# Experts' activations kept in the PSUM bank of their tile, and two routing operations of the sixth step issued later

## The chip, the cores and the metric

One core of a Trainium2 chip runs the whole program. The metric is the device time of one execution in microseconds (us). Of the kernel before, three timed runs gave 265.44, 258.33 and 261.19 us, with a median of 261.19 us; the profiled execution took 257.1 us.

## The reference

The input is x (16 sequences of 128 tokens, width 128), a context of the same shape and a mask. Two residual blocks follow each other, all in float32:

```
x = x + tanh(g_xattn) * attention(layernorm(x), ctx, ctx, mask)     # 16 heads of 8, projections 128 x 128
x = x + tanh(g_ffn)   * experts(layernorm(x))
experts(x):  scores = softmax(x @ gate_w.T)            # 8 experts
             idx = top 2 of (scores + gate_b); rw = scores at idx, 0 elsewhere
             h  = silu((x @ w1 + b1) * (x @ w3 + b3))  # per expert, hidden width 176
             y  = sum over experts of rw * (h @ w2 + b2), plus one shared expert, unweighted
```

Every expert is computed for every token; the routing weight multiplies the activations.

## The kernel before

**Two stages.** The first stage is attention, in steps j = -4 to 7 (`FIRST_STEP` to `LAST_STEP`), where a step works on several pairs of sequences at different depths of a pipeline. The second stage is the experts. The hidden rows of the nine experts (8 x 176 routed, 176 shared) are stacked into 1584 rows and cut into 13 tiles of 128 rows (`TILES`); the tokens are cut into 4 chunks of 512 (`CHUNKS`). So there are 52 tiles of 128 x 512, numbered n = 0 to 51; tile n has m = n % 13. Tile m = 12 is a short one: 48 rows and the bias rows, with a single group of three products. Tiles 0 and 1 are started inside the last attention step.

**One tile.** In the order in which its data flows, with the line of each operation:
- TensorE `layer1(n)`: three matmuls into the tile's z3 bank and then three into its z1 bank (L1226, L1227, L1228; the short tile L1220 to L1222). There are three banks of each kind (`Z_RING` = 3), taken in turn: the tensors score_banks, bank (qk_bank and in_bank) and prob_banks.
- ScalarE `copy_z3(n)` (L670, short tile L667): z3 bank plus bias into SBUF (z3, a view of the tile named stack).
- VectorE `gate(n)` (L931): (z1 bank + bias) x z3, one operand in PSUM and one in SBUF, written to z in SBUF (also a view of stack).
- ScalarE `silu(n)` (L736): z to act, a ring of three SBUF buffers; the short tile's goes to act_last in SBUF.
- VectorE `weigh(n)` (L1004): act times the routing weights of weight_rows, both in SBUF, into hid (a view of xin, two buffers). For tile m = 11, which is all shared expert, it is a copy (L1001).
- ScalarE `cut_hi(n)` (L741): the rounded high part hid_hi. GpSimd (POOL) `cut_hidden(n)` (L557): the low part hid_lo = hid - hid_hi. For the last two tiles VectorE does it (`late_lo`, L1009).
- TensorE `layer2(n)`: three matmuls (L1288, L1289, L1294), the last of which needs hid_lo. They are issued four tiles later (`LAG` = 4), behind `layer1(n + 4)`.

**Order of the work.** Each engine executes its instructions in the order in which they are written out. In an iteration of the experts' loop ScalarE does copy_z3(n), silu(n-1), cut_hi(n-2); VectorE does gate(n), weigh(n-1); POOL does cut_hidden(n-2); TensorE does layer1(n), layer2(n-4). A function `behind_attention(n)` on each engine slips the rest of attention, the second normalisation and the routing of later tokens in between: VectorE's routing of the last eight sequences, `route(2, ...)`, is issued in fours ahead of gate at n = 15 to 19. At the ends of chunks come copy_y (L746), transposes turn_y (L1300) and the sum finish (L1015).

**What holds a buffer.** `layer1(n)` writes z3 bank after the copy of tile n-3 (`s_z3_sb`), and z1 bank after gate(n-3) (`s_z`). `silu(n)` waits until weigh(n-3) has read the act buffer (`s_hid`). `weigh(n)` waits until the low part of tile n-2 is cut.

**Routing.** `route(group, first, last)` issues operations first to last of 23 small chained VectorE operations (0 to 22) on 128 x 32 or 128 x 64 elements; each waits for the one before. Operations 7 and 13 are L897, 8 and 14 are L899. In step j = 6 VectorE's order is: divide(10), row_max(14, 0), operations 8 to 14 of group 0, residual(4) (L852), row_max(14, 1) (L825), cut_max(14) (L834), divide(11) (L842, L845), operations 15 to 22, row_max(15, 0) (L825). TensorE's turn_xn2(3) (L1181) waits until residual(4) has read the bank that it writes. POOL cuts the weights (L497) and the normalised tokens (L492) in the same step.

Of the kernel before, what the change touches and what calls it, by code (L numbers as in the profile page):

```python
# [13 lines left out]
P = 128  # L14
# [8 lines left out]
TILES = -(-ROWS // P)  # L23
BIAS_ROW = 64
CHUNK = 512
# [17 lines left out]
Z_RING = 3  # L43
# [12 lines left out]
def build(nc, xc, mk, wqkvo, cols, rows, gate_w, ident, experts, expert_cols, out):  # L56
# [5 lines left out]
    with ExitStack() as ctx:  # L62
        def sb(name, shape, dt=F32):
            return ctx.enter_context(nc.sbuf_tensor(name, shape, dt))

        def sem(name):
            return ctx.enter_context(nc.semaphore(name))
# [9 lines left out]
        z1_bank = [score_banks[:, 0, :], qk_bank[:, :], prob_banks[:, 0, :]]  # L77
        z3_bank = [score_banks[:, 1, :], in_bank[:, :], prob_banks[:, 1, :]]
# [68 lines left out]
        z3 = stack[:, 0].rearrange("p w i t -> p (w i t)").bitcast(F32).rearrange("p (k t) -> p k t", t=CHUNK)  # L147
        z = stack[:, 2].rearrange("p w i t -> p (w i t)").bitcast(F32).rearrange("p (k t) -> p k t", t=CHUNK)
        hid = xin[:].rearrange("p k i c -> p k (i c)")
        act = sb("act", [P, Z_RING, CHUNK])  # L150
        act_last = sb("act_last", [P, CHUNK])
        hid_hi = sb("hid_hi", [P, HID_RING, CHUNK], F32R)
        hid_lo = sb("hid_lo", [P, HID_RING, CHUNK], F32R)
# [77 lines left out]
        s_z1 = sem("s_z1")  # L231
        s_z3 = sem("s_z3")
        s_z3_sb = sem("s_z3_sb")
        s_z = sem("s_z")
        s_act = sem("s_act")
        s_hid = sem("s_hid")
# [12 lines left out]
        def need(eng, s, value):  # L249
            if value > 0:  # L250
                eng.wait_ge(s, value)
# [8 lines left out]
        def pair_exists(k):  # L260
            return 0 <= k < PAIRS

        def batch_exists(b):
            return 0 <= b < B

        def tile_of(n):
            return divmod(n, TILES)
# [18 lines left out]
            return 16 * (k // 2 + 1) + (16 if k % 2 == 0 else 0)  # L286

        def act_of(n):
            return act_last[:] if n % TILES == TILES - 1 else act[:, n % Z_RING]

        def qk_of(k, w):

# [285 lines left out]
        def _(act_e):  # L578
# [152 lines left out]

            def silu(n):
                act_e.wait_ge(s_z, n + 1)
                need(act_e, s_hid, n - Z_RING + 1)
                k = REST if n % TILES == TILES - 1 else P
                act_e.activation(act_of(n)[0:k], z[0:k, n % Z_RING], ACT.Silu).then_inc(s_act, 1)  # L736

# [42 lines left out]
        def _(dve):  # L780
            def pad_k(n):
                for a in (32, 96):
                    dve.memset(stack[a:a + 32, n, 1].rearrange("p h t -> p (h t)").bitcast(F32), BF16_ONES)\
                        .then_inc(s_pad_k, 1)
# [11 lines left out]
            def add_of_mask(k):  # L796
                dve.wait_ge(s_mk[k % 2], 16 * (k // 2 + 1))
                need(dve, s_shifted, 4 * (k - MASK_RING + 1))
                need(dve, s_swap[k % MASK_RING], 32 * (k // MASK_RING))
                dve.tensor_scalar(mask_add[:, k % MASK_RING], mask_in[:, k % 2], 0.0, MASKED,  # L800
                                  ALU.is_equal, ALU.mult).then_inc(s_mask, 1)
# [19 lines left out]
            def row_max(b, h):  # L821
                dve.wait_ge(s_score, 2 * b + h + 1)
                if h == 0:
                    need(dve, s_c_t, b - 1)
                dve.tensor_reduce(neg_max[:, b % 2, :, 0, G * h:G * h + G],  # L825
                                  score_banks[:, :, :].rearrange("p g (h k) -> p g h k", h=G), AX.X, ALU.max,
                                  negate=True).then_inc(s_max, 1)
# [9 lines left out]
            def divide(b):  # L837
                dve.wait_ge(s_value_t, b + 1)

                t = value_bank[:, 2 * P:4 * P].rearrange("p (h g c) -> p g h c", g=2, c=16)  # L840
                r = recip[:].rearrange("p (g h c) -> p g h c", g=2, c=1)
                dve.reciprocal(r, t[:, :, :, DK:DK + 1]).then_inc(s_recip, 1)  # L842
                dve.wait_ge(s_recip, b + 1)
                need(dve, s_attn_t, b // 2 - 1)
                dve.tensor_tensor(attn[:, b % 4].rearrange("p (g h d) -> p g h d", g=2, d=DK), t[:, :, :, 0:DK],  # L845
                                  r.broadcast_to([P, 2, GROUP, DK]), ALU.mult).then_inc(s_attn, 1)
# [87 lines left out]
            for j in range(FIRST_STEP, LAST_STEP + 1):  # L934
                if batch_exists(2 * j - 2):
                    divide(2 * j - 2)
                if j == FIRST_STEP:
                    pad_k(0)
                    pad_k(1)
                if j < 0 and pair_exists(j + 3):  # L940
                    add_of_mask(j + 3)
                if batch_exists(2 * j + 2):
                    row_max(2 * j + 2, 0)
                if j >= 0 and pair_exists(j + 3):
                    add_of_mask(j + 3)
                if j == 5:
                    route(0, 0, 1)
                if j == 6:
                    route(0, 8, 14)
                if j == LAST_STEP:  # L950
                    route(1, 0, 1)
                if pair_exists(j - 2):
                    residual(j - 2)
                if pair_exists(j + 4):
                    stats1(j + 4)
                if j == FIRST_STEP:
                    dve.wait_ge(s_first, N_FIRST)
                if j == FIRST_STEP + 2:
                    dve.wait_ge(s_tanh, 1)
                if batch_exists(2 * j + 2):  # L960
                    row_max(2 * j + 2, 1)
                    cut_max(2 * j + 2)
                if batch_exists(2 * j - 1):
                    divide(2 * j - 1)
                if j < -1 and pair_exists(j + 3):
                    cut_qk1(j + 3)
                if j == FIRST_STEP + 2:
                    pad_k(2)
                    dve.memset(last_rows[:], 1.0).then_inc(s_ones, 1)
                    dve.memset(act_last[:], 0.0).then_inc(s_rest, 1)  # L970
                if j == 6:
                    route(0, 15, 22)
                if j == LAST_STEP:
                    gate(0)
                if batch_exists(2 * j + 3):
                    row_max(2 * j + 3, 0)
                if j >= -1 and pair_exists(j + 3):
                    cut_qk1(j + 3)
                if j == 5:
                    route(0, 2, 7)  # L980
                if pair_exists(j - 2):
                    stats2(j - 2)
                if batch_exists(2 * j + 3):
                    row_max(2 * j + 3, 1)
                    cut_max(2 * j + 3)
# [63 lines left out]
        def _(pe):  # L1049
# [134 lines left out]
            def route(k):  # L1184
                pe.wait_ge(s_xn2_t_sb, k + 1)
                for i in range(2):
                    mm = pe.matmul(out_bank[:, i * E:(i + 1) * E], xn2_t[:, i * P:(i + 1) * P], gate_sb[:],
                                   start=True, stop=True)
                mm.then_inc(s_logit, 1)
# [9 lines left out]
            def layer1(n):  # L1199
                c, m = tile_of(n)  # L1200
                cols_m, tok = slice(m * P, (m + 1) * P), slice(c * CHUNK, (c + 1) * CHUNK)
                k = n % Z_RING
                if m == 0:
                    pe.wait_ge(s_xlo, 2 * c + 2)
                if c == 0:

                    pe.wait_ge(s_wlo, -(-(m + 1) * P // WSLICE))
                if n == 0:
                    pe.wait_ge(s_max, 2 * B)
                if n == 1:  # L1210
                    pe.wait_ge(s_weight_sb, 1)
                    pe.wait_ge(s_rest1, 2 * PAIRS)
                    pe.wait_ge(s_c_t_sb, B)
                    pe.wait_ge(s_v_sb, B)
                if n == 2:
                    pe.wait_ge(s_exp, 2 * B)
                if m == TILES - 1:
                    pe.wait_ge(s_z, n - Z_RING + 1)
                    w, o, done = 0, z1_bank[k], s_z3
                    pe.matmul(o, we_hi[:, w, cols_m], x_hi[:, tok], start=True, stop=False)  # L1220
                    pe.matmul(o, we_hi[:, w, cols_m], x_lo[:, tok], start=False, stop=False)
                    pe.matmul(o, we_lo[:, w, cols_m], x_hi[:, tok], start=False, stop=True).then_inc(done, 1)  # L1222
                    return
                for w, o, done, read in ((1, z3_bank[k], s_z3, s_z3_sb), (0, z1_bank[k], s_z1, s_z)):
                    need(pe, read, n - Z_RING + 1)
                    pe.matmul(o, we_hi[:, w, cols_m], x_hi[:, tok], start=True, stop=False)  # L1226
                    pe.matmul(o, we_hi[:, w, cols_m], x_lo[:, tok], start=False, stop=False)  # L1227
                    pe.matmul(o, we_lo[:, w, cols_m], x_hi[:, tok], start=False, stop=True).then_inc(done, 1)  # L1228
# [165 lines left out]
```

## Time and profile before

| | |
|---|---|
| median of three timed runs | 261.19 us (258.33 to 265.44) |
| profiled execution | 257.1 us |
| its span on the core | 255.3 us |
| TensorE matmul busy | 218.4 us, 86% |
| VectorE (DVE) busy | 199.6 us, 78% |
| GpSimd (POOL) busy | 171.8 us, 67% |
| ScalarE (ACT) busy | 166.8 us, 65% |
| mean granted clock | 0.978 |

The span runs from the first to the last instruction seen on the core, and the execution's time is 1.8 us more. Busy shares are averages over both stages. A matmul's duration overlaps the next one's, so the pace of TensorE is read from the distance between the starts.

### The profile page before, as it was taken

What the parts mean: (1) busy time and instruction counts of PE and PEld (TensorE: products, weight loads), DVE (VectorE), ACT (ScalarE), POOL (GpSimd) and SP (SyncE); (2) the same over time, 40 slices, a digit from 0 to 9 for tenths busy, and PEclk for the clock granted to TensorE, in tenths of its full rate; (3) what the DMA queues carried; (4) which work ended last, traced back from release to release, by engine and by line L of the source; (5) the groups of instructions that cost most, each with busy time, mean ns of one, the idle gap of its engine ahead of it and who ended that gap; (6) DMA issues with size and microseconds to landing.
All of it is one profiled execution on the core that took longest, in us unless ns stands there. A gap on an engine that the chain in (4) does not pass through costs nothing.

```text
span 255.3 us, 5814 instructions
## 1 busy us (share of the span) xinstructions
PE 218.4 (86%) x2024; PEld 153.5 (60%) x2024; DVE 199.6 (78%) x388; ACT 166.8 (65%) x317; POOL 171.8 (67%) x193
## 2 busy tenths in 40 slices
PE   0554789999999989699987999899899999999962
PEld 0232445665676656366765778676688876888631
DVE  6364857898897979973599968799988899889861
ACT  2220137776677757369786879886898877887841
POOL 5983856779999676458459797544577755775730
PEclk9999999999999999989999999999999999999985
DMA  7169666767655463202524332132372543164101
GB/s 218 55 165 267 171 194 180 228 188 215 187 149 148 140 188 84 55 2 64 111 72 113 91 108 79 44 88 94 116 153 70 140 155 103 46 145 142 43 1 42
DMA packets 28663, 30.98 MB, mean 121 GB/s; under 512 B 4345, under 2 KB 20985, under 8 KB 28633
## 3 DMA queue, kind: packets, MB, share of 16 engines
q1 hardware_dynamic: 26848, 29.60, 41.9%
q10 hardware_dynamic: 760, 0.79, 1.2%
q0 software_dynamic: 1024, 0.21, 0.5%
q8 instruction: 16, 0.26, 0.4%
q14 instruction: 15, 0.11, 0.1%
HBM read 25.07 MB, written 4.26 MB: 115 GB/s over the span
## 4 chain that ended last, share of the span: by engine, by line
PE 39%; POOL 25%; DVE 14%; issue 12%; DMA 4%; SPq 2%; POOLq 1%; ACT 1%; DVEq 0%
POOL hid_lo L557 11%; DVE neg_max L825 4%; PE bank L1294 3%; POOL xn L455 3%; PE bank L1288 3%; DVE xin L1004 3%; PE bank L1289 3%; DMA stack<-max_t 2%; PE bank L1142 2%; PE score_banks L1082 2%; POOL stack L504 2%; PE score_banks L1106 2%; DMA xin<-xc 2%; PE score_banks L1228 2%; PE score_banks L1227 2%
## 5 line engine op out<-in xcount | busy, mean ns | idle before, releaser
L557 POOL TENSOR_TENSOR hid_lo<-xin,hid_hi 128x512 fp32r<-128x512 f32 x50 | 71.5, 1436 | 37.2 <-ACT hid_hi L741 34.6
L1004 DVE SCALAR_TENSOR_TENSOR xin<-act,ecols_sb,weight_rows 128x512 f32<-128x512 f32 x44 | 51.1, 1162 | 7.7 <-POOL hid_lo L557 6.5
L825 DVE TENSOR_REDUCE neg_max<-score_banks 128x8 f32<-128x1024 f32 x32 | 39.1, 1220 | 10.4 <-PE score_banks L1106 10.0
L741 ACT ACTIVATE hid_hi<-xin 128x512 fp32r<-128x512 f32 x52 | 32.6, 627 | 15.7 <-DVE xin L1004 14.1
L610 ACT ACTIVATE probs<-prob_banks 128x1024 f32<-128x1024 f32 x32 | 32.5, 1014 | 12.8 <-PE prob_banks L1119 12.8
L504 POOL DMA_DIRECT2D stack<-max_t x32 | 19.9, 623 | 19.5 <-ACT max_t L603 19.1
L736 ACT ACTIVATE act<-stack 128x512 f32<-128x512 f32 x48 | 30.1, 627 | 2.8 <-DVE stack L931 2.5
L1294 PE MATMUL bank<-hid_lo,we_hi 128*128 128x512 f32 x52 | 22.6, 435 | 4.5 <-POOL hid_lo L557 4.0
L1288 PE MATMUL bank<-hid_hi,we_hi 128*128 128x512 f32 x52 | 21.7, 417 | 0.8 <-ACT hid_hi L741 0.7
L1289 PE MATMUL bank<-hid_hi,we_lo 128*128 128x512 f32 x52 | 20.6, 395 | 0.0
L1082 PE MATMUL score_banks<-mask_add,ident_bf 64*64 64x512 bf16 x64 | 14.3, 440 | 6.5 <-DVE neg_max L825 5.1
L1142 PE MATMUL bank<-probs,v_one 128*32 128x128 f32 x512 | 18.1, 285 | 0.6 <-issue 0.5
L1106 PEld LDWEIGHTS score_banks<-stack 48*128 48x128 bf16 x256 | 8.0, 101 | 17.7 <-issue 12.7
L1106 PE MATMUL score_banks<-stack 48*128 48x128 bf16 x256 | 14.2, 237 | 4.0 <-DMA stack<-parts_scratch 4.0
L1294 PEld LDWEIGHTS bank<-hid_lo,we_hi 128*128 128x128 f32 x52 | 10.0, 192 | 12.0 <-POOL hid_lo L557 9.3
L931 DVE SCALAR_TENSOR_TENSOR stack<-score_banks,ecols_sb,stack 128x512 f32<-128x512 f32 (+1 forms) x18 | 13.4, 745 | 4.2 <-ACT stack L670 1.6
L1142 PEld LDWEIGHTS bank<-probs,v_one 128*32 128x32 f32 x512 | 13.6, 113 | 2.4 <-issue 1.3
L931 DVE SCALAR_TENSOR_TENSOR stack<-prob_banks,ecols_sb,stack 128x512 f32<-128x512 f32 (+1 forms) x17 | 12.6, 744 | 2.3 <-issue 1.5
L486 POOL TENSOR_SCALAR xn<-x,mv,rstd 128x128 f32<-128x128 f32 x16 | 13.9, 875 | 0.7
L1082 PE MATMUL score_banks<-mask_swap,ident_bf 64*64 64x512 bf16 x64 | 14.3, 443 | 0.0
L931 DVE SCALAR_TENSOR_TENSOR stack<-bank,ecols_sb,stack 128x512 f32<-128x512 f32 (+1 forms) x17 | 12.6, 744 | 2.1 <-ACT stack L670 0.8
L1119 PE MATMUL prob_banks<-stack 51*128 51x128 bf16 x256 | 13.3, 225 | 1.1 <-DMA stack<-max_t 0.9
(151 smaller groups left out, 579.1 us busy)
## 6 DMA issues: line engine op xcount, KB each, us to landing
weight_rows<-routing_scratch SPq DMA_DIRECT2D x16, 256.0 KB, 3.3
parts_scratch<-qk_parts SPq DMA_DIRECT2D x7, 384.0 KB, 3.2
stack<-parts_scratch SPq DMA_DIRECT2D x14, 192.0 KB
we_in<-experts SPq DMA_DIRECT2D x7, 312.0 KB, 4.1
xin<-xc SPq DMA_DIRECT2D x8, 256.0 KB, 4.2
mask_in<-mk SPq DMA_DIRECT2D x8, 256.0 KB, 3.3
stack<-parts_scratch SPq DMA_DIRECT2D x14, 128.0 KB
weight_rows<-routing_scratch SPq DMA_DIRECT2D x8, 224.0 KB, 3.0
```

The source lines that it names most:

```text
L557: pool.tensor_tensor(hid_lo[:, n % HID_RING], hid[:, n % HID_SLOTS], hid_hi[:, n % HID_RING], ALU.subtract).then_inc(s_hid_lo, 1)
L610: act_e.activation(probs[:, n % PROB_RING], prob_banks[:, :, :], ACT.Exp, scale=QSCALE)\
L736: act_e.activation(act_of(n)[0:k], z[0:k, n % Z_RING], ACT.Silu).then_inc(s_act, 1)
L741: act_e.activation(hid_hi[:, n % HID_RING], hid[:, n % HID_SLOTS], ACT.Copy).then_inc(s_hid_hi, 1)
L825: dve.tensor_reduce(neg_max[:, b % 2, :, 0, G * h:G * h + G], score_banks[:, :, :].rearrange("p g (h k) -> p g h k", h=G), AX.X, ALU.max, ...
L931: dve.scalar_tensor_tensor(z[0:i, k], z1_bank[k][0:i], ecols_sb[0:i, 0, m:m + 1], z3[0:i, k], ALU.add, ALU.mult).then_inc(s_z, 1)
L1004: dve.scalar_tensor_tensor(hid[:, k], act_of(n), ecols_sb[:, 2, m:m + 1], rows_m, ALU.add, ALU.mult).then_inc(s_hid, 1)
L1082: pe.matmul(o[to:to + 64, g, :].rearrange("p (n k) -> p n k", n=G), ident_bf[a:a + 64, a:a + 64], m.rearrange("p (n k) -> p n k", n=1).bro ...
L1142: mm = pe.matmul(value_bank[32 * n:32 * n + 32, h * P:(h + 1) * P], v_one[:, b // 2 % STACK_RING, b % 2, at:at + 32], probs[:, (2 * b + h) ...
L1288: pe.matmul(y_bank[c % 2][:, :], we_hi[:, 2, cols_m], hid_hi[:, k], start=m == 0, stop=False)
L1289: pe.matmul(y_bank[c % 2][:, :], we_lo[:, 2, cols_m], hid_hi[:, k], start=False, stop=False)
L1294: pe.matmul(y_bank[c % 2][:, :], we_hi[:, 2, cols_m], hid_lo[:, k], start=False, stop=m == TILES - 1)\
```

## The change

The SBUF ring act is dropped. `silu(n)` now writes into `z1_bank[n % 3]`, over the product that gate(n) has read, and weigh(n) reads it there. The short tile keeps act_last. With that the z1 bank is free only after weigh: `layer1(n)` waits for `s_hid` where it waited for `s_z`. silu no longer waits for `s_hid`, except for the short tile, which waits for the one 13 tiles before. In step 6, operations 13 and 14 of the routing move from ahead of residual(4) to behind divide(11); no operation is added or dropped, and no DMA is touched.

```diff
-        act = sb("act", [P, Z_RING, CHUNK])
         act_last = sb("act_last", [P, CHUNK])
...
         def act_of(n):
-            return act_last[:] if n % TILES == TILES - 1 else act[:, n % Z_RING]
+            return act_last[:] if n % TILES == TILES - 1 else z1_bank[n % Z_RING]
...
             def silu(n):
                 act_e.wait_ge(s_z, n + 1)
-                need(act_e, s_hid, n - Z_RING + 1)
+                if n % TILES == TILES - 1:
+                    need(act_e, s_hid, n - TILES + 1)
...
                 if j == 6:
-                    route(0, 8, 14)
+                    route(0, 8, 12)
...
                 if j == 6:
-                    route(0, 15, 22)
+                    route(0, 13, 22)
...
                 if m == TILES - 1:
-                    pe.wait_ge(s_z, n - Z_RING + 1)
+                    pe.wait_ge(s_hid, n - Z_RING + 1)
...
-                for w, o, done, read in ((1, z3_bank[k], s_z3, s_z3_sb), (0, z1_bank[k], s_z1, s_z)):
+                for w, o, done, read in ((1, z3_bank[k], s_z3, s_z3_sb), (0, z1_bank[k], s_z1, s_hid)):
                     need(pe, read, n - Z_RING + 1)
```

## Rows read from the trace of the kernel before

**Rows 1.** Busy time by stretch: us, busy us (instructions) of each engine, granted clock, DMA.
```profile
105.30:109.40 4.10, 2.86 (x39) 1.81 (x43) 3.76 (x16) 0.89 (x3) 0.01 (x1) 0.75 0.29 78
128.00:157.00 29.00, 26.53 (x132) 20.50 (x132) 24.87 (x46) 22.89 (x46) 23.02 (x21) 1.00 0.38 102
157.00:187.00 30.00, 27.97 (x134) 20.36 (x133) 26.92 (x47) 24.35 (x41) 17.21 (x14) 1.00 0.28 84
187.00:214.60 27.60, 27.05 (x119) 21.56 (x118) 23.76 (x28) 23.09 (x41) 18.86 (x14) 1.00 0.49 122
242.40:255.30 12.90, 6.11 (x17) 3.11 (x16) 5.24 (x7) 3.97 (x7) 2.34 (x2) 0.69 0.07 22
```

**Rows 2.** Timeline of TensorE: first z1 product of tiles 27 and 28.
```profile
189.73 0.39 PE L1226 MATMUL score_banks<-x_hi,we_hi 128*128 128x512 f32 x1
191.79 0.39 PE L1226 MATMUL bank<-x_hi,we_hi 128*128 128x512 f32 x1
```

**Rows 3.** Groups of instructions, shapes apart: busy us, mean ns, idle before.
```profile
L557 POOL TENSOR_TENSOR hid_lo<-xin,hid_hi 128x512 fp32r<-128x512 f32 x50 | 71.5, 1436 | 37.2 <-ACT hid_hi L741 34.6 <-PE bank L1294 2.6
L1004 DVE SCALAR_TENSOR_TENSOR xin<-act,ecols_sb,weight_rows 128x512 f32<-128x512 f32 x44 | 51.1, 1162 | 7.7 <-POOL hid_lo L557 6.5 <-ACT act L736 1.1
L736 ACT ACTIVATE act<-stack 128x512 f32<-128x512 f32 x48 | 30.1, 627 | 2.8 <-DVE stack L931 2.5
...
L670 ACT ACTIVATE stack<-bank,ecols_sb 128x512 f32<-128x512 f32 x16 | 10.9, 681 | 0.4 <-PE bank L1228 0.3
...
L1001 DVE COPY xin<-act 128x512 f32<-128x512 f32 x4 | 1.6, 408 | 0.0
```

**Rows 4.** Single lines, weigh, gate, a routing operation: duration min/median/max in ns.
```profile
L1004 DVE SCALAR_TENSOR_TENSOR xin<-act,ecols_sb,weight_rows x44: 733/1121/1794, 128.3 to 242.2; 128x512 f32<-128x512 f32 x44
...
L931 DVE SCALAR_TENSOR_TENSOR stack<-prob_banks,ecols_sb,stack x17: 732/746/752, 129.6 to 241.0; 128x512 f32<-128x512 f32 x16, 48x512 f32<-48x512 f32 x1
...
L897 DVE TENSOR_TENSOR r_pick<-r_bias,r_max x6: 191/208/1966, 97.5 to 169.1; 128x32 f32<-128x32 f32 x4, 128x64 f32<-128x64 f32 x2
```

**Rows 5.** Timelines of POOL and VectorE, two places where they overlap.
```profile
166.60 1.31 POOL L557 TENSOR_TENSOR hid_lo<-xin,hid_hi 128x512 fp32r<-128x512 f32 x1 [1.29 <-ACT hid_hi L741]
166.68 0.74 DVE L931 SCALAR_TENSOR_TENSOR stack<-bank,ecols_sb,stack 128x512 f32<-128x512 f32 x1
...
205.67 1.30 POOL L557 TENSOR_TENSOR hid_lo<-xin,hid_hi 128x512 fp32r<-128x512 f32 x1 [1.29 <-ACT hid_hi L741]
206.11 1.41 DVE L1004 SCALAR_TENSOR_TENSOR xin<-act,ecols_sb,weight_rows 128x512 f32<-128x512 f32 x1
```

**Rows 6.** Timelines of VectorE, POOL and TensorE in step 6.
```profile
102.77 1.97 DVE L897 TENSOR_TENSOR r_pick<-r_bias,r_max 128x32 f32<-128x32 f32 x1
104.77 0.60 DVE L899 TENSOR_TENSOR r_pick<-r_pick,rows_sb 128x32 f32<-128x32 f32 x1
105.29 0.47 DVE L852 SCALAR_TENSOR_TENSOR x<-bank,tanh_g,x 128x256 f32<-128x256 f32 x1
...
103.09 1.51 POOL L497 TENSOR_TENSOR we_lo<-we_in,we_hi 128x624 fp32r<-128x624 f32 x1
...
102.17 0.71 PE L1173 MATMUL bank<-w_sb,attn_t 128*128 128x128 f32 x4
...
105.91 0.41 PE L1181 MATMUL bank<-ident_sb,xn 128*128 128x128 f32 x2 [1.55 <-DVE x L852]
```

**Rows 7.** Timeline of TensorE, early experts' stage.
```profile
139.18 0.41 PE L1181 MATMUL bank<-ident_sb,xn 128*128 128x128 f32 x2 [1.06 <-DVE x L852]
```

**Rows 8.** Timelines: first z1 product of tile 22, and weigh(19).
```profile
176.79 0.39 PE L1226 MATMUL bank<-x_hi,we_hi 128*128 128x512 f32 x1
...
178.29 1.39 DVE L1004 SCALAR_TENSOR_TENSOR xin<-act,ecols_sb,weight_rows 128x512 f32<-128x512 f32 x1
```

**Rows 9.** Timeline of TensorE, end of the span.
```profile
240.78 0.39 PE L1222 MATMUL score_banks<-x_hi,we_lo 128*128 128x512 f32 x1
249.02 0.63 PE L1294 MATMUL bank<-hid_lo,we_hi 128*128 128x512 f32 x1
```

## The prediction

> **What bounds the kernel now.** I began with the busy time by stretch and then read the starts of the matmuls. In the experts' stage TensorE sets the pace: two neighbouring tiles start their z1 product 2.06 us apart [rows 2], which is nine matmuls at 0.229 us. It is not quite full, though. Of 128 to 157 us it is busy 26.53 of 29.00, of 157 to 187 us 27.97 of 30.00, of 187 to 214.6 us 27.05 of 27.60, and at the end, from 242.4 us on, 6.11 of 12.90 [rows 1]. What makes it stop is the reach of the chain weigh, high part, low part, so next I read the groups and single lines of that chain. POOL's subtraction takes 1.44 us in the mean and waits 34.6 us for the high part; weigh takes 1.16 us in the mean [rows 3].
>
> The mean hides two kinds. A weigh takes between 0.733 and 1.794 us, while gate, of the same shape and operation, takes 0.732 to 0.752 us every time [rows 4]. The timelines say why. At 166.6 us POOL's subtraction and a gate overlap and neither is lengthened (1.31 and 0.74 us). At 205.67 us a subtraction takes 1.30 us, and the weigh that starts inside it ends 0.55 us after it, at 207.52 us, having taken 1.41 us [rows 5]. So a weigh that meets POOL is held until POOL is done. Gate has one operand in PSUM and one in SBUF; weigh has both in SBUF. That is the one difference of form that matters here, since both carry a bias column in SBUF too.
>
> The same hold shows in attention's step 6. Operation 13 takes 1.97 us beside POOL's cut of the weights, and operation 14 takes 0.60 us; residual starts behind them at 105.29 us, and TensorE has then stood 1.55 us for it [rows 6]. After that stop TensorE's granted clock is 0.75 in the mean over the next 4.1 us [rows 1].
>
> **The change part by part.**
>
> *Weigh reads PSUM.* It takes gate's form, so I price it at gate's 0.745 us where it was 1.16: 44 x 0.42 = 18 us less on VectorE, and POOL is no longer held by weigh either. Little of that is time of the kernel, because VectorE is not the bound in most of the stage. What counts is the idle time of TensorE that it removes, stretch by stretch.
> - 128 to 157 us: TensorE is idle 2.47 us [rows 1]. Held weighs, the longest of 1.79 us [rows 4], push the residual of the last pair, for which TensorE waits 1.06 us [rows 7]. Two or three of them give back over 2 us on VectorE. I take 1.8; bounds 0 and 2.5.
> - 187 us to the end of the loop: one chunk is 12 x 9 + 6 = 114 matmuls, 26.2 us at 0.229, and about 0.4 for four transposes: 26.6, against 27.6 [rows 1, 2]. That is 1.0 a chunk, and there are two such chunks. I take 1.8; bounds 0.8 and 2.2.
> - The end: the last product of layer 1 ends at 241.17 us, the last matmul of layer 2 starts at 249.02 us [rows 9]. One pass of the chain unheld is copy 0.68, gate 0.74, silu 0.63, weigh 0.75, high part 0.63 (silu's shape) and low part 0.74 (gate's shape), with about 0.35 between them: 4.5 us, so 245.7 at the earliest, 3.3 us sooner. The tiles before still share the engines, so I take 2.2; bounds 1.0 and 3.3.
>
> *The copy of tile m = 11.* It was 0.408 us [rows 3], and reads PSUM now. Bounds are 0.408 and gate's 0.745; I take 0.7, four times 0.3 us more on VectorE, hidden behind a PE pace of 2.06 us per tile against gate and weigh of 1.5. In the last chunk it is 0.3 us at most of the end, inside that bound.
>
> *Silu writes PSUM.* No row has ScalarE writing there. The nearest are 0.627 us from SBUF to SBUF and 0.681 us with a PSUM source [rows 3]. I take 0.63; the bound above is 0.68, and as nothing excludes a gain, the bound below is 0.57, the same step downward. ScalarE's three operations of a tile start 0.57, 0.52 and 0.52 us apart at the closest, estimated as their durations less the 0.1 us by which each overlaps the next: 1.6 of 2.06 us. The price falls into that slack.
>
> *The new wait: z1 bank only after weigh.* Behind it on TensorE stand the z1 products, layer2(n-4) and all later tiles; all other engines wait for those. In steady state, counted from the start of z1(n), gate(n+1) ends at 2.06 + 1.7 = 3.8 us and weigh(n) behind it at 4.6, against 3 x 2.06 = 6.2 for z1(n+3): 1.6 us to spare, 0.9 where finish (0.7) comes between. It bites where VectorE is behind, from n = 15 to 19, where four routing operations come with each tile, at 0.21 us in the median [rows 4] and some 0.25 from start to start. There weigh(19) ends at 179.68 us and the z1 product of tile 22 started at 176.79 [rows 8], 2.9 us too early for the new rule. With weigh at 0.75 VectorE needs about 1.0 + 0.66 + 0.66 = 2.3 us per tile there (it took 2.6), so most of this lead is made up, but not all: walking through tiles 16 to 21 with these durations I find new stops of 0.6, 0.2, 0.2 and 1.1 us, against some 3 us of old stops at the low part that go. I take a net gain of 0.6; bounds -1.5 and 2.0.
>
> *The two routing operations.* Without them residual can start at 102.9 us, as soon as its projection is done (102.17 + 0.71), instead of 105.29 [rows 6]: 2.4 us. They are paid later at about 0.22 each, 0.45 us ahead of row_max(15, 0), where POOL has nothing running (0.01 us busy in 105.3 to 109.4 [rows 1]); cut_max, whose operands are all in SBUF, may be held by POOL for 0.25 us. No DMA and no queue is passed. Leaves 1.7 us on VectorE, and TensorE's clock need not fall. I take 1.5; bounds 0 and 2.4, the former if DMAs or ScalarE are next.
>
> **The sum** is 1.5 + 1.8 + 0.6 + 1.8 + 2.2 = 7.9 us: a span of 247.4 for 255.3, an execution of 249.2 for the profiled 257.1. The median of the timed runs stands 4.1 above the profiled execution; against it the sum gives 253.3. I forecast 253.
>
> **A rule weighed against a row.** Gate with its PSUM operand has a median of 0.746 us, and the quickest weigh from SBUF 0.733 [rows 4]: 0.01 us apart. The Trainium skill (Perfetto Trace Analysis, section Optimizing Scalar/DVE Operations) puts VectorE's access to PSUM at some 125 ns and to SBUF at some 60, which speaks against reading activations from PSUM. By that rule each weigh would cost 0.065 us more, of which five in the routing tiles and three at the end lie on the path: the sum would be 7.4. I go by the row.
>
> **The rivals.**
> 1. *The new wait takes back part* (0.20). TensorE becomes bound to weigh wherever VectorE is late. For it: the 2.9 us at tile 22 [rows 8]. Against: VectorE's own work shrinks at the same place. Then 157 to 187 us gives -1.5 instead of 0.6, and 128 to 157 us half, 0.9: gain 4.9, so 256.3.
> 2. *Slower: weigh stays held* (0.07). If the hold came from POOL's reading and any SBUF operand of weigh (weight_rows stays one), weigh would stay at 1.16 us while the new wait counts. It decides when weigh's mean stays above about 1.1 us. The price is 2.9 us at tile 22, and 0.8 in each of two later chunks (in one, weigh ended at 207.52 [rows 5], 0.8 after the product that would now wait for it), 4.5 in all, less 1.5 for the routing: +3.0, so 264.2. Silu at 0.68 and the copies could take it over 2%. Against: gate keeps its time through every overlap [rows 4, 5].
> 3. *The gains don't reach the end* (0.13): the stops move to the next engine (ScalarE's exp table in routing, POOL, whose 1.3 us stay) and only the end and the routing count, 2 to 3.7 us: 258.5.
>
> **How the numbers follow.** My forecast has 0.60, with its own range 250 to 256. The timed runs before spread over 7 us, and the terms' bounds reach from a gain of about 3 to one of 11, so the range is 247.5 to 259.5: forecast, rival 1 and most of rival 3. A measurement of this kernel can tell about 2% (5.2 us) from no change. Faster by more: nearly all of the forecast, half of rival 1, a little of 3: 0.70. Within 2%: 0.25. Slower by more: most of it rival 2 at its worst, 0.05.
>
> **What would show it.** Right: weigh at 0.75 us with hardly any spread, POOL's subtraction at 1.3; operation 13 at 0.2 us and residual near 103; chunks of 26.6 to 26.9 us; the last layer 2 matmul within 7 us of the last layer 1 product. Wrong: weigh with maxima over 1 us; z1 products (first of L1226 in a bank) that wait for weigh outside 160 to 178 us; a silu above 0.7 us; a granted clock that falls at the new stops.

## The result and the profile after

The changed kernel takes 251.06 us (median of 4 runs, 250.64 to 254.98) where the kernel before took 260.85 beside it. The ratio is 0.965, with a 95% interval of 0.956 to 0.974: faster. Forecast were 253 us and a range of 247.5 to 259.5. Timed again beside the routing alone (below), the ratio was 0.957 (0.952 to 0.962). The profiled execution has a span of 248.8 us, 6.5 less than before.

First the groups of instructions of the changed kernel, shapes apart (busy us, mean ns, idle before). Lines are one further down than before from L736 on.

```profile
L557 POOL TENSOR_TENSOR hid_lo<-xin,hid_hi 128x512 fp32r<-128x512 f32 x50 | 65.5, 1310 | 39.0 <-ACT hid_hi L742 37.9 <-PE bank L1295 1.0
...
L1005 DVE SCALAR_TENSOR_TENSOR xin<-score_banks,ecols_sb,weight_rows 128x512 f32<-128x512 f32 x15 | 11.1, 742 | 0.5 <-POOL hid_lo L557 0.4
...
L737 ACT ACTIVATE score_banks<-stack 128x512 f32<-128x512 f32 x16 | 9.5, 596 | 0.6 <-DVE stack L932 0.6
...
L1005 DVE SCALAR_TENSOR_TENSOR xin<-act_last,ecols_sb,last_rows 128x512 f32<-128x512 f32 x4 | 3.9, 974 | 1.3 <-POOL hid_lo L557 1.3
...
L1002 DVE COPY xin<-score_banks 128x512 f32<-128x512 f32 x1 | 0.7, 673 | 0.0
```

Against [rows 3]: weigh is down from 1162 to 742 ns, POOL's subtraction from 1436 to 1310, silu into PSUM takes 596 where it took 627, and the copy of tile m = 11 takes 673 for 408. Only the four short tiles, whose activations stay in SBUF (act_last), still have a mean of 974. The same view of the single line (min/median/max in ns) shows the spread that was 733 to 1794 in [rows 4]:

```profile
L1005 DVE SCALAR_TENSOR_TENSOR xin<-score_banks,ecols_sb,weight_rows x15: 734/742/752, 129.1 to 234.9; 128x512 f32<-128x512 f32 x15
...
L1005 DVE SCALAR_TENSOR_TENSOR xin<-act_last,ecols_sb,last_rows x4: 753/753/1639, 156.4 to 241.0; 128x512 f32<-128x512 f32 x4
```

Next the busy time by stretch, cut at nearly the same work as [rows 1]. Behind the length stand, as there, the busy us (and instructions) of TensorE's matmuls, TensorE's weight loads, VectorE, ScalarE and GpSimd, then the granted clock, the busy share of the DMA engines and GB/s:

```profile
127.00:153.00 26.00, 25.04 (x131) 20.05 (x130) 21.40 (x47) 21.80 (x47) 19.96 (x21) 1.00 0.35 104
153.00:185.00 32.00, 30.11 (x144) 22.51 (x143) 26.18 (x50) 27.21 (x46) 18.07 (x15) 1.00 0.36 96
185.00:211.50 26.50, 26.50 (x120) 21.70 (x119) 18.99 (x27) 22.81 (x41) 16.67 (x13) 1.00 0.48 125
```

TensorE has no idle time left in a later chunk (26.50 of 26.50), and VectorE's busy time there is 18.99 us for 23.76. In the stretch of the routing TensorE still lacks 1.89 us.

In the waits (us in total, times, longest), TensorE's for the low part were 9.3 us on the weight loads in 14 and are 1.5 in 2; in their place stand waits for weigh ahead of L1227, the z1 products:

```profile
POOL hid_lo L557 <- ACT hid_hi L742: 37.9, 43, 2.2
PEld score_banks L1227 <- DVE xin L1005: 2.1, 3, 1.2
...
PEld bank L1295 <- POOL hid_lo L557: 1.5, 2, 1.1
PEld bank L1227 <- DVE xin L1005: 1.3, 2, 1.0
PEld prob_banks L1227 <- DVE xin L1005: 0.9, 1, 0.9
```

At the end, in TensorE's timeline, the last product of layer 1 and the last of layer 2 are 6.0 us apart, where they were 8.2 in [rows 9]:

```profile
237.17 0.39 PE L1223 MATMUL score_banks<-x_hi,we_lo 128*128 128x512 f32 x1
...
243.17 0.49 PE L1295 MATMUL bank<-hid_lo,we_hi 128*128 128x512 f32 x1
```

To see where the 6.5 us came from, I compare when the same instruction starts in both timelines. "Tile n" is the first z3 product of that tile.

| from, to | before, us | changed, us | change |
|---|---|---|---|
| fourth to fifteenth sequence's max (40.5 to 100.5), untouched code | 60.04 | 62.66 | +2.6 |
| fifteenth's max (14, 0) to tile 0, with the moved routing | 16.68 | 14.77 | -1.9 |
| tile 2 to tile 13 | 28.43 | 26.06 | -2.4 |
| tile 13 to tile 26 | 32.38 | 31.92 | -0.5 |
| tile 26 to tile 39 | 27.70 | 26.61 | -1.1 |
| tile 39 to last z1 product | 25.66 | 25.23 | -0.4 |
| last z1 product to end of layer 2 | 9.32 | 6.95 | -2.4 |
| from there to the end of the span | 5.65 | 5.14 | -0.5 |

From tile 0 to tile 2 it is 8.96 us in both. The first line is chance: no instruction there differs, and the granted clock is 1.00 throughout it in both profiles. What differs most is how long TensorE waits for the transfers that put max_t into stack. In the waits of that stretch, before and changed (us in total, times, longest):

```profile
PE prob_banks L1119 <- DMA stack<-max_t: 0.9, 2, 0.6
```

```profile
PE prob_banks L1120 <- DMA stack<-max_t: 3.1, 3, 1.8
```

Over the twelve profiles of this study beside that of the kernel before, the untouched stretch took between 60.3 and 62.9 us. The profiled span thus understates the change, and the table's other lines add to 9.2 us. The medians are 9.8 us apart.

### The profile page after: what moved, and what is told of

Same layout as the page of the kernel before. It is cut to its first block, busy times and chain, and to the rows that moved or that the text cites. A ratio compares the mean times of both kernels' runs of the same rounds, so it can differ in the third digit from the quotient of the medians.

```text
span 248.8 us, 5768 instructions
## 1 busy us (share of the span) xinstructions
PE 212.9 (86%) x2024; PEld 152.5 (61%) x2024; DVE 179.6 (72%) x388; ACT 166.4 (67%) x317; POOL 163.1 (66%) x193
## 4 chain that ended last, share of the span: by engine, by line
POOL 34%; PE 20%; issue 19%; DVE 13%; DMA 9%; SPq 2%; POOLq 1%; ACT 1%; DVEq 0%
POOL hid_lo L557 21%; DMA stack<-max_t 7%; DVE neg_max L826 4%; POOL xn L455 3%; POOL stack L504 3%; PE bank L1143 2%; PE score_banks L1083 2%; DMA xin<-xc 2%; PE score_banks L1107 2%; DVE xin L1005 2%; PE prob_banks L1120 2%; PE prob_banks L1083 2%; DVE stack L784 1%; POOL xn L486 1%; POOL we_lo L497 1%
## 5 line engine op out<-in xcount | busy, mean ns | idle before, releaser
L557 POOL TENSOR_TENSOR hid_lo<-xin,hid_hi 128x512 fp32r<-128x512 f32 x50 | 65.5, 1310 | 39.0 <-ACT hid_hi L742 37.9
L610 ACT ACTIVATE probs<-prob_banks 128x1024 f32<-128x1024 f32 x32 | 32.5, 1014 | 14.2 <-PE prob_banks L1120 14.2
L1295 PE MATMUL bank<-hid_lo,we_hi 128*128 128x512 f32 x52 | 21.0, 405 | 1.2 <-POOL hid_lo L557 0.6
L1143 PE MATMUL bank<-probs,v_one 128*32 128x128 f32 x512 | 17.3, 275 | 0.6 <-issue 0.5
L1143 PEld LDWEIGHTS bank<-probs,v_one 128*32 128x32 f32 x512 | 13.1, 109 | 2.1 <-issue 1.2
L1227 PE MATMUL score_banks<-x_hi,we_hi 128*128 128x512 f32 x32 | 13.1, 408 | 0.9 <-DVE xin L1005 0.8
L670 ACT ACTIVATE stack<-score_banks,ecols_sb 128x512 f32<-128x512 f32 x16 | 10.9, 684 | 4.3 <-PE score_banks L1229 4.2
L1227 PE MATMUL bank<-x_hi,we_hi 128*128 128x512 f32 x32 | 12.9, 405 | 0.6 <-DVE xin L1005 0.6
L455 POOL TENSOR_SCALAR xn<-xin,mv,rstd 128x128 f32<-128x128 f32 x16 | 12.8, 804 | 0.9
```

Of the source, the lines that this page charges most:

```text
L557: pool.tensor_tensor(hid_lo[:, n % HID_RING], hid[:, n % HID_SLOTS], hid_hi[:, n % HID_RING], ALU.subtract).then_inc(s_hid_lo, 1)
L610: act_e.activation(probs[:, n % PROB_RING], prob_banks[:, :, :], ACT.Exp, scale=QSCALE)\
L1143: mm = pe.matmul(value_bank[32 * n:32 * n + 32, h * P:(h + 1) * P], v_one[:, b // 2 % STACK_RING, b % 2, at:at + 32], probs[:, (2 * b + h) ...
L1295: pe.matmul(y_bank[c % 2][:, :], we_hi[:, 2, cols_m], hid_lo[:, k], start=False, stop=m == TILES - 1)\
```

## The experiments

**The two halves apart.** The first experiment has the routing alone, the second the PSUM part alone.

```diff
 e1_route_only, against the kernel before
-                    route(0, 8, 14)
+                    route(0, 8, 12)
...
-                    route(0, 15, 22)
+                    route(0, 13, 22)
 e2_psum_only, against the changed kernel
-                    route(0, 8, 12)
+                    route(0, 8, 14)
...
-                    route(0, 13, 22)
+                    route(0, 15, 22)
```

> The kernel before with only the two routing operations of step 6 moved; the experts' stage is untouched. My theory: the whole 1.9 us that the changed kernel's step 6 gained on VectorE (from the max of sequence 14 to the one of sequence 15) comes from this and is kept to the end: 1.5 to 2 us faster than before, ratio 0.993, operation 13 at 0.2 us, residual(4) within 0.3 us of its projection, granted clock 1.00 behind it. Rival: the gain is swallowed in the last attention step by transfers or ScalarE: ratio 1.00 with the first experts' tile less than 0.5 us earlier against the max of sequence 14.

> The changed kernel with the two routing operations put back ahead of residual(4). My theory: the experts' stage alone gives 7 us (2.4 + 0.5 + 1.1 + 0.4 + 2.2 by stretch, and 0.6 behind the last matmul): ratio 0.972 against before, weigh 0.74 us in every instance, POOL's subtraction 1.30. Rival: the routing part carries more than 2 us of the measured 9, by TensorE's clock; then this stays above 0.978.

Measured: the routing alone 0.9973 (0.9931 to 1.0014), the PSUM part alone 0.9725 (0.9633 to 0.9818). The second is as expected, though its interval does not exclude the rival's 0.978; its experts' stage from tile 2 to the end of layer 2 takes 116.80 us where the changed kernel's takes 116.77 and the one before 123.49. The routing came out lower than expected and not clear of nothing. The timeline shows that the hold itself was gone in this profile. Here, in the changed kernel's VectorE timeline, are the operations that took 1.97 and 0.60 us in [rows 6], and the residual that stood behind them:

```profile
105.19 0.18 DVE L896 TENSOR_REDUCE r_max<-r_bias 128x4 f32<-128x32 f32 x1
105.57 0.48 DVE L853 SCALAR_TENSOR_TENSOR x<-bank,tanh_g,x 128x256 f32<-128x256 f32 x1 [0.20 <-PE bank L1174]
...
108.59 0.18 DVE L898 TENSOR_TENSOR r_pick<-r_bias,r_max 128x32 f32<-128x32 f32 x1
108.81 0.19 DVE L900 TENSOR_TENSOR r_pick<-r_pick,rows_sb 128x32 f32<-128x32 f32 x1
```

Residual now waits for its projection and for nothing else. But TensorE still stands behind this place, for row_max(15, 0), and what varies is the clock after that stop. With the routing alone it stood 1.22 us, and the granted clock was 0.74 and then 0.69 (busy time by stretch), where 1.00 is the level of 2.4 GHz and 0.50 that of 1.2:

```profile
110.00:113.00 3.00, 1.84 (x25) 1.02 (x26) 2.12 (x6) 0.15 (x1) 1.12 (x4) 0.74 0.03 4
113.00:116.00 3.00, 3.00 (x29) 1.96 (x29) 1.91 (x7) 2.41 (x4) 1.54 (x2) 0.69 0.02 5
```

The changed kernel has two profiles, its first and the one of a later timing (below). TensorE stands 1.33 us in each and is busy 1.67 of the 3 us in each; behind it the clock stayed at 1.00 in the first and was 0.50 in the second:

```profile
110.00:113.00 3.00, 1.67 (x32) 1.12 (x28) 2.46 (x10) 0.76 (x3) 1.12 (x4) 1.00 0.04 7
113.00:116.00 3.00, 3.00 (x58) 2.08 (x55) 2.28 (x7) 2.78 (x6) 2.24 (x3) 1.00 0.00 0
```

```profile
110.00:113.00 3.00, 1.67 (x34) 0.97 (x28) 2.61 (x10) 0.97 (x3) 1.20 (x3) 1.00 0.06 12
113.00:116.00 3.00, 3.00 (x30) 2.06 (x24) 2.32 (x7) 1.94 (x3) 2.37 (x4) 0.50 0.00 0
```

The kernels with the routing spread and with the products apart (below) have stops of 1.32 and 1.33 us at this place too, and the clock fell behind each.

**The routing alone, again.**

> The kernel before with only the two routing operations of step 6 moved, timed again with more rounds, since the first time (ratio 0.9973, 0.9931 to 1.0014) did not separate it from nothing. My theory, after the profiles: from the max of sequence 14 to the first experts' tile the kernels with the old order took 16.7, 16.7, 19.3 and 19.4 us, and those with the new one 14.8, 16.2, 16.2 and 16.3, so it is worth 0.5 to 2.5 us: ratio 0.990 to 0.998, below 1 with its interval. Rival: the difference of the profiles is the chance of the clock, and the edit gives nothing: ratio 0.998 to 1.002.

> The changed kernel itself, beside the routing alone on one chip, so that the part of the experts' stage can be read as the quotient of the two. My theory: 0.965 against before, and 0.970 to 0.975 against the routing alone, which is the 6.7 us between the third experts' tile and the last matmul of layer 2 in the profiles (6.72 and 6.69 us). Rival: a quotient above 0.978, by which the profiles overstate the stage.

Measured: 0.985 (0.9775 to 0.9925) for the routing alone, below the 0.990 to 0.998 that I expected, and 0.957 (0.952 to 0.962) for the changed kernel beside it. The quotient of 0.972 is as expected, and the same as the PSUM part alone gave. Over the profiles the distance from the max of the fifteenth sequence to tile 0 was 16.7, 16.7, 19.3 and 19.4 us in the old order, and 14.8, 16.2, 16.2, 16.2, 16.2 and 16.3 in the new one. So the routing gives something, but its two timings (0.7 and 3.9 us) have intervals that do not meet; I can only put it between nothing much and 4 us, with 0.4 to 4.6 us between single profiles.

**The new wait alone.** The kernel before, with act in SBUF and only TensorE's wait changed.

```diff
-                    pe.wait_ge(s_z, n - Z_RING + 1)
+                    pe.wait_ge(s_hid, n - Z_RING + 1)
...
-                for w, o, done, read in ((1, z3_bank[k], s_z3, s_z3_sb), (0, z1_bank[k], s_z1, s_z)):
+                for w, o, done, read in ((1, z3_bank[k], s_z3, s_z3_sb), (0, z1_bank[k], s_z1, s_hid)):
```

> The kernel before with act in SBUF as it was, and only TensorE's new wait: the z1 bank of tile n waits for weigh(n-3) instead of gate(n-3). This is the price of the wait where weigh is held as before. My theory: the wait alone is 2.5 to 4.5 us slower (2.9 us at tile 22, 0.5 to 0.9 in each later chunk), ratio 1.010 to 1.017, weigh unchanged at 1.1 to 1.2 us. Rival: the stops at the low part shrink by as much as the new stops cost, because TensorE waited anyway: ratio 1.000 to 1.005.

Measured: 1.0015 (0.9976 to 1.0054). My theory failed and the rival held. Weigh was as slow as before and TensorE did wait for it. Single line, waits and TensorE's timeline of this kernel:

```profile
L1004 DVE SCALAR_TENSOR_TENSOR xin<-act,ecols_sb,weight_rows x44: 735/1116/1790, 131.9 to 247.1; 128x512 f32<-128x512 f32 x44
```

```profile
PEld score_banks L1226 <- DVE xin L1004: 4.1, 5, 1.5
PEld bank L1226 <- DVE xin L1004: 3.6, 6, 1.0
PEld prob_banks L1226 <- DVE xin L1004: 2.9, 6, 1.4
PEld bank L1294 <- POOL hid_lo L557: 2.0, 3, 1.2
```

```profile
166.21 0.50 PE L1226 MATMUL bank<-x_hi,we_hi 128*128 128x512 f32 x1 [0.60 <-DVE xin L1004]
...
169.48 0.50 PE L1226 MATMUL prob_banks<-x_hi,we_hi 128*128 128x512 f32 x1 [0.92 <-DVE xin L1004]
```

Between tiles 13 and 26 the distances of the starts hold 4.7 us of such stops ahead of z1 products, and none ahead of the low part, where the kernel before had 2.6. That stretch is 1.8 us longer. From tile 26 to 39 it is 0.5 us shorter and from there to the last z1 product 0.9 longer; behind that 1.6 us come back. From tile 2 to the end of layer 2 it is 123.99 us for 123.49: +0.5. What TensorE lost in the new wait it would have lost at the low part.

**What holds weigh.** In the kernel before, POOL's subtraction is replaced by something that reads nothing.

```diff
-                pool.tensor_tensor(hid_lo[:, n % HID_RING], hid[:, n % HID_SLOTS], hid_hi[:, n % HID_RING],
-                                   ALU.subtract).then_inc(s_hid_lo, 1)
+                pool.memset(hid_lo[:, n % HID_RING].bitcast(F32), 0.0).then_inc(s_hid_lo, 1)
```

> The kernel before, where POOL's subtraction of the low part (L557) is replaced by a memset of hid_lo to zero, which reads nothing; the low part's product is thereby left out of the result. Weigh still has both operands in SBUF and still overlaps POOL. Theory A (weigh is held because both it and POOL read SBUF through one shared way): weigh falls to 0.73 to 0.76 us in all instances where it meets L557. Theory B (any POOL instruction at work holds a VectorE instruction with two SBUF operands): weigh keeps maxima over 1 us wherever it starts inside the memset.

The lines of weigh and of POOL (min/median/max in ns; from the subtraction on, lines are one up from the kernel before):

```profile
L1003 DVE SCALAR_TENSOR_TENSOR xin<-act,ecols_sb,weight_rows x44: 735/743/753, 129.8 to 234.2; 128x512 f32<-128x512 f32 x44
...
L557 POOL MEMSET hid_lo<- x50: 522/527/532, 131.3 to 236.8; 128x512 f32 x50
```

And in the timeline one of the places where weigh starts while the memset is at work:

```profile
131.30 0.53 POOL L557 MEMSET hid_lo<- 128x512 f32 x1 [1.83 <-ACT hid_hi L740]
131.75 0.74 DVE L1003 SCALAR_TENSOR_TENSOR xin<-act,ecols_sb,weight_rows 128x512 f32<-128x512 f32 x1
```

Weigh with both operands in SBUF takes 0.74 us in all 44 instances. 42 of the 48 weighs overlap a memset, though only 5 start inside one (25 started inside the subtraction in the kernel before, and each of the 25 was held), and none of them is held. Theory A holds. The memset is also another operation and a shorter one, so that it is the reading rests on this one edit. This agrees with the Trainium skill (SBUF — State Buffer, section Who interferes with whom), by which a VectorE instruction with two SBUF inputs contends with a GpSimd instruction that reads SBUF, and not with one that only writes it. The single execution took 247.12 us; its stage from tile 2 to the end of layer 2 took 112.47 us, 4.3 less than the changed kernel's, but there POOL's work is also 0.53 for 1.31 us long.

The changed kernel holds the same comparison from the other side, with POOL's subtraction as it was. Twelve of its weighs start inside a subtraction: eleven read PSUM and take 0.73 to 0.75 us, and the twelfth, a short tile's with its activations in SBUF (act_last), takes 1.64. In the timelines of POOL and VectorE, the twelfth and one of the eleven:

```profile
156.15 1.30 POOL L557 TENSOR_TENSOR hid_lo<-xin,hid_hi 128x512 fp32r<-128x512 f32 x1 [0.46 <-ACT hid_hi L742]
156.36 1.64 DVE L1005 SCALAR_TENSOR_TENSOR xin<-act_last,ecols_sb,last_rows 128x512 f32<-128x512 f32 x1
...
162.37 1.29 POOL L557 TENSOR_TENSOR hid_lo<-xin,hid_hi 128x512 fp32r<-128x512 f32 x1 [0.33 <-ACT hid_hi L742]
162.96 0.74 DVE L1005 SCALAR_TENSOR_TENSOR xin<-prob_banks,ecols_sb,weight_rows 128x512 f32<-128x512 f32 x1
```

**What is left in the stretch of the routing.** In the changed kernel TensorE stands 2.6 us ahead of z1 products between tiles 13 and 26. The view is TensorE's timeline:

```profile
160.97 0.50 PE L1227 MATMUL bank<-x_hi,we_hi 128*128 128x512 f32 x1 [0.57 <-DVE xin L1005]
...
163.75 0.50 PE L1227 MATMUL prob_banks<-x_hi,we_hi 128*128 128x512 f32 x1 [0.43 <-DVE xin L1005]
```

Two edits of the changed kernel aim at it: routing operations spread over more tiles, and other work of TensorE ahead of the wait. In the second, `layer1(n, (0,))` is the z3 products and `layer1(n, (1,))` the z1 products.

```diff
 e4_spread
-                if 15 <= n <= 19:
-                    route(2, 4 * (n - 15) + 2, 4 * (n - 15) + (6 if n == 19 else 5))
+                if 15 <= n <= 21:
+                    route(2, 3 * (n - 15) + 2, 3 * (n - 15) + 4)
 e6_apart
+APART, APART_END = 15, 23
...
+                if APART <= n < APART_END:
+                    layer1(n, (0,))
+                    layer2(n - LAG)
+                    layer1(n, (1,))
+                    behind_attention(n)
...
```

> The changed kernel with the routing of the last eight sequences (operations 2 to 22) spread over seven tiles, three at each of n = 15 to 21, instead of four or five at n = 15 to 19. In the changed kernel TensorE's z1 products wait for weigh at tiles 15 to 21, 2.6 us in all. My theory: VectorE's work per tile is the limit there; with three operations it is about 2.1 us a tile, the pace of TensorE, so 1.0 to 1.6 us are won (ratio against before 0.960 for the 0.965 of the changed kernel) and the stretch from tile 13 to tile 26 falls from 31.9 to under 30.9 us. Rival: the lag comes from ScalarE's two table loads for exp at 158 to 161 us, and only drains slower: under 0.4 us.

> The changed kernel where, for tiles 15 to 22, TensorE issues the three matmuls of layer2(n-4) between the z3 and the z1 products of tile n, so that 0.69 us of other work stands in front of the wait for weigh. My theory: it hides up to 0.69 us at each of the stops (0.28, 0.73, 0.59, 0.95 us at tiles 15, 16, 17, 21), and gives 0.5 to 1.2 us between tiles 13 and 26. Rival: weigh is on one closed loop (z1, gate, silu, weigh, z1) that VectorE's order sets, so TensorE only waits in another place: 0.2 us or less.

Measured against before: spread 0.9621 (0.9547 to 0.9695), apart 0.9635 (0.9571 to 0.9699). The intervals overlap each other and the changed kernel's. The profiles are finer: from tile 13 to tile 26 it took 30.34 us with the spread and 31.44 with the products apart, for 31.92. The spread won 1.6 us, as VectorE's work per tile would have it; the order of the products 0.5, the bottom of what I expected.

**The ten routing operations of step 6 later, and everything together.**

```diff
-                if j == 6:
-                    route(0, 13, 22)
                 if j == LAST_STEP:
                     gate(0)
                 if batch_exists(2 * j + 3):
                     row_max(2 * j + 3, 0)
+                if j == 6:
+                    route(0, 13, 22)
```

> The changed kernel with operations 13 to 22 of the routing behind row_max(15, 0) in step 6 instead of ahead of it. In the changed kernel TensorE is busy only 1.67 of the 3 us from 110 to 113, waiting for that max. My theory: the max starts 2.0 us sooner, and 0.7 to 1.5 us reach the experts' stage; its distance from the max of sequence 14 falls from 7.5 to about 5.5 us. Rival: row_max(15, 1) behind the ten operations is the next to be waited for and takes all back: the first experts' tile stands where it stood against the max of sequence 14 (14.8 us behind it).

> The changed kernel with all three edits: routing of the last group spread over seven tiles, layer2 between z3 and z1 for tiles 15 to 22, and operations 13 to 22 of step 6 behind row_max(15, 0). My theory: spread and apart work on the same stops, so together about 1.5 us, and the later routing 1 us: ratio against before 0.955 (0.950 to 0.960). Rival: no sum, at the level of the changed kernel, 0.965.

> The changed kernel with the routing of the last group spread over seven tiles and operations 13 to 22 of step 6 behind row_max(15, 0), but layer2 in its old place. With all three edits the stretch from tile 13 to tile 26 took 30.5 us, with the spread alone 30.3. My theory: once the routing is spread, TensorE's order there is worth nothing, so this is as fast as with all three: ratio 0.950 to 0.960, the stretch 30.3 us. Rival: layer2 between the products helps where the clock or an earlier start makes the stops longer: 0.5 us or more slower than with all three.

Measured: later routing 0.9624 (0.956 to 0.9689), all three edits 0.9556 (0.9503 to 0.961), spread and later routing without the products apart 0.9531 (0.9469 to 0.9593). From the fifteenth sequence's max to tile 0 the three took 15.4, 14.2 and 14.2 us. The changed kernel took 14.8 where its clock stayed up and 16.2 in its second profile. So most of the 2 us is taken back by the next max, as the rival said (1.6 of 2.0 in the last two), and 0.6 is kept against the changed kernel's better profile. The first of the three took 15.4 because the hold of [rows 6] fell on another operation: operation 11 (L906 there) took 2.17 us beside POOL's cut of the weights, where it takes 0.19 in the last of the three, and row_max(15, 0) came 1.2 us later for it. VectorE's and POOL's timeline of the first:

```profile
103.16 2.17 DVE L906 SCALAR_TENSOR_TENSOR r_bias<-r_sel,r_bias 128x32 f32<-128x32 f32 x1
...
103.69 1.51 POOL L497 TENSOR_TENSOR we_lo<-we_in,we_hi 128x624 fp32r<-128x624 f32 x1
```

In each of the four profiles with the old order one operation of the routing is held in this way, three times operation 13 for 1.97 us and once operation 11 for 2.65, and in this one of the nine in which operations 13 and 14 stand behind residual(4). Moving operations 13 and 14 thus takes away the usual meeting, but not the hold itself. The granted clock from 104 to 122 us was 1.00 throughout in these three profiles, and fell in five of the six that have the routing's new place alone (the exception is the changed kernel's first): where it happens it is worth another 1.4 us (16.2 for 14.8 in the changed kernel's two profiles). Tile 13 to tile 26 took 30.5 us with all three and 30.4 without the products apart: once the routing is spread, the order of the products is worth nothing. The last kernel is the simplest of the best: 247.20 us beside 259.66 of the kernel before. Its interval still overlaps those of the changed kernel's two timings, so the further gain is seen in the profiles (115.20 us for 116.77 from tile 2 to the end of layer 2) and not in the timed ratios.

## Why the forecast was right, and where it was not

**Weigh at gate's price** (0.745): 0.742 measured, and every instance with its activations in PSUM. The cause named, both operands in SBUF while POOL is at work, is shown by removing either side of it, and the memset narrows it to POOL's reading. POOL's own time fell with it, by 0.13 us.

**The prices of PSUM.** Silu 0.63 taken, 0.596 measured, inside the bounds 0.57 to 0.68 and on the side of a gain. The copy 0.7 taken, 0.673 measured. For weigh there are now two medians of the same instruction unheld: 743 ns from SBUF (memset kernel) and 742 from PSUM. The Trainium skill's figures in Perfetto Trace Analysis (section Optimizing Scalar/DVE Operations), some 65 ns more for VectorE on PSUM, are not what weigh's rows show, and the copy's 265 ns more is four times as much. For ScalarE it has 42 ns less, and silu with its output in PSUM took 31 less.

**The stretches.** 128 to 157 us: 1.8 forecast, 2.4 measured. The routing stretch: 0.6 and 0.5; the walk found four new stops with 2.1 us in all, and the distances of the starts show 0.3, 0.7, 0.6, 0.1 and 1.0 us at tiles 15, 16, 17, 20 and 21, 2.6 in all. The rest of the loop: 1.8 and 1.5. The end: 2.2 and 2.4, with 0.5 more behind the last matmul, where the transposes took 0.27 us each at a granted clock of 1.00 for 0.42 at 0.50. The forecast did not count that. The terms of the stage were 6.4 together, the measured ones 6.7 to the end of layer 2 (123.49 against 116.77); the sum is closer than its terms, since 0.6 too little in the first is in part made up by 0.3 too much in the third.

**The routing.** 1.5 forecast from holds and a clock that need not fall; 1.9 in the profiles, 0.7 and 3.9 in two timings. The mechanism is there (operation 13 from 1.97 to 0.18 us, residual at its projection), and the size is not settled by these runs, because the clock behind that place varies and the hold can fall on another operation. That 1.5 lies between the two timings is no confirmation of it. "TensorE's clock need not fall" came true in the first profile of the changed kernel and not in its second.

**The step that missed** is in the second rival: I priced the new wait with weigh held at 2.9 + 0.8 + 0.8 us, the distance by which weigh came too late for the old start of the z1 product. Alone it cost 0.15% of the time (-0.24 to 0.54), and 0.5 us in the stage. The distance is not a cost: in the kernel before, TensorE started those z1 products early and stood later at the low part (2.6 us between tiles 13 and 26), and the wait only moved that stop forward. The rival, less its 1.5 us for the routing, would hardly have been slower than the kernel before.

## What to carry to other kernels

Look for instructions of one form whose duration has two values, and compare them with a sibling that has only one: here min, median and max of two lines (733/1121/1794 and 732/746/752) gave both the cause and the price. An operand moved to PSUM took VectorE out of GpSimd's hold, at the cost of a bank held for longer; that cost showed only at tiles 15 to 21, where VectorE, which frees the bank, was behind. How far an instruction was late for a new rule (4.5 us in all) was far above the rule's price (0.5 us); the stops that the rule replaces have to be taken off. Moving one instruction out of a meeting of two engines leaves its neighbours in reach of it: look at several profiles for who is held.

## What the runs showed of the hardware

The clock: in each of the four profiles with the old order of step 6 TensorE stood there, and each showed a fall. Here the kernel before (104 to 107 us, then 107 to 110) and the one with the wait alone; the third figure from the right is the granted clock:

```profile
104.00:107.00 3.00, 0.82 (x8) 0.38 (x12) 2.93 (x5) 1.41 (x2) 1.31 (x2) 1.00 0.34 96
107.00:110.00 3.00, 3.00 (x49) 2.10 (x53) 2.69 (x13) 1.10 (x2) 0.54 (x1) 0.56 0.05 11
```

```profile
104.00:107.00 3.00, 0.84 (x18) 0.50 (x14) 2.90 (x6) 1.02 (x1) 1.76 (x2) 0.97 0.28 66
107.00:110.00 3.00, 2.59 (x26) 1.25 (x26) 2.73 (x11) 0.38 (x1) 0.00 (x0) 0.50 0.15 43
110.00:113.00 3.00, 3.00 (x40) 2.36 (x37) 2.27 (x8) 1.56 (x3) 1.62 (x4) 0.50 0.03 4
113.00:116.00 3.00, 3.00 (x31) 1.64 (x32) 1.22 (x1) 1.01 (x2) 2.05 (x3) 0.50 0.00 0
```

TensorE stood 1.55 and 0.63 us in the first and 2.19 and 0.38 in the second; the clock was low for some 3 us in one and some 10 in the other, and the distance to tile 0 was 16.7 and 19.4 us. With the same stop of 1.33 us the changed kernel's clock fell once and once not (above). I had priced a stop by its own length; here what follows it varies by 2.7 us from run to run, and so do, it seems, the kernels' times (before: 256.4 to 265.4 us over the study). That the scatter of the times comes from there was not tested by itself, and it is not the only source: the untouched stretch of attention varied by 2.8 us (60.0 to 62.9) over the profiles, with TensorE's waits for max_t. Also unexpected: ScalarE's silu is 31 ns shorter with its output in PSUM than in SBUF.
